# Attention with a mixture of experts on eight cores: the second pair of row maxima moved behind the second piece of scores

## The chip, the cores and the metric

The kernel runs on one Trainium2 chip, on 8 cores at once. Each core computes one of the 8 sequences by itself. The metric is the device time of the slowest core, in microseconds (us).

The engines of a core, as the profile names them: PE is TensorE (PEld its weight loads), DVE is VectorE, ACT is ScalarE, POOL is GpSimd, SP is SyncE, which issues the DMAs. Each runs its own list of instructions in order, and they are tied together by semaphores.

## The reference

What is computed, for x of 8 x 512 x 128, H = 16 heads of 64:

```python
qkv = layernorm(x) @ W_qkv + b_qkv                       # q, k, v: 8 x 512 x 16 x 64
scores = einsum('nqhd,nkhd->nhqk', q, k)
attention = softmax(scores / sqrt(64), axis=3)
out = einsum('nhql,nlhd->nqhd', attention, v)
x = x + out.reshape(n, l, 1024) @ W_out + b_out
x = x + experts(layernorm(x))   # top 2 of 8 experts (silu(g) * u, then down), and one shared expert
```

## The kernel before

Heads are taken in pairs, a pair is a unit: 8 units, u = 0 to 7 (`LAST` = 7). All products that need it are done in split precision: a value is kept as a high part, rounded, and a low part, the rest. The high part is written by ScalarE, the low part by VectorE or GpSimd.

For one unit:

- `pe_qk` computes q and k of two heads into `qk_bank` (two PSUM banks). ScalarE writes the high parts (`act_hi`, L643), VectorE the low parts (`dve_lo`, L704) into `nat`. The low part reads `qk_bank` again, so `qk_bank` is free only when `dve_lo` is done. `put` copies `nat` by DMA into `qk`, the form that the scores use.
- `pe_max` (L370) multiplies a 128-query tile j of both heads, high parts only, 64 rows of the array for each head: a **pair** of matmuls, one bank each. Pairs 0 and 2 go into `ox_bank`, 1 and 3 into `qk_bank` (`max_pair`). VectorE reduces each pair to row maxima (`dve_max`, L718, semaphore `s_mx`). The maxima are transposed (`pe_mt`, L380), turned into a row (`m_row`, L729) and put by DMA into `qk`, as the shift inside the exp.
- `pe_scores` (L414, L415) computes one of four **pieces** i of the scores: head h = i // 2, half i % 2, into one of two score buffers. ScalarE takes the exp twice (`act_exp`, L673 and L674: `e` and the high part `prob`), GpSimd forms the low part of the probabilities (`p_low`, L680).
- `pe_pv` (L426 to L428) multiplies the probabilities with v into the first half of `ox_bank`. VectorE normalises (`dve_norm`, L737 and L740). Then come the transposes of the result (`pe_ot`, L445), its high and low parts (L686, L698) and the product with the output weights.

These steps are interleaved over three units by hand. `pe_unit(u)`, for u = 1 to 5, takes the scores of unit u, the maxima of v = u + 1 and q and k of u + 2. Its order on TensorE: pairs 0 and 1 of v; scores piece 1 of u; the second head's pv of u - 1; scores piece 2; pairs 2 and 3 of v; scores piece 3; a chunk of the value projection (`pe_v`, L184 to L186, into `ox_bank`), which waits for the reduction of pair 2; pv of u, first head; q and k of u + 2; scores piece 0 of v. `pe_unit_last` (u = 6) has pairs 2 and 3 right behind scores piece 1, and its pair 3 waits for the reduction of pair 1 (`s_mx` at 4 * v + 2).

VectorE's order in `dve_unit(u)`: reduction of pairs 0 and 1; in u = 2 and 3 the low part of half the output weights (`wo_low`, L259); normalisation of u - 1; reduction of pairs 2 and 3; and the low parts. In the texts below the pairs 0, 1, 2, 3 are called first, second, third and fourth.

TensorE waits before pair 0 for the high parts of q and k of v and for the normalisation and the low part of an earlier unit (they free `ox_bank`), and before pair 1 for the low parts (`s_ql`, `s_kl`; they free `qk_bank`). Before scores piece 1 it waits for the exp of the piece two before it, and before pv for the low probabilities and for the reduction of pair 0 (`s_mx` at 4 * v + 1), which frees `ox_bank`.

After the attention follow a second layer norm, the router and nine experts (split weights come from `expert_hi` on ScalarE and `expert_lo`, L267, on GpSimd or VectorE).

Of the kernel before, what the change touches and what calls it, by code (L numbers as in the profile page):

```python
# [36 lines left out]
def build_program():  # L37
# [16 lines left out]
    with ctx:  # L54
# [12 lines left out]
        def wait(eng, s, n):  # L67
            if n > 0:
                eng.wait_ge(s, n)
# [108 lines left out]
        def put_count(u):  # L178

            return PUT * ((u + 1) // 2)  # L180
# [119 lines left out]
        def max_pair(u, j):  # L300

            if u == 0:
                return (s_bank[0], s_bank[1], qk_pair, qk_pair)[j]
            return (ox_pair, qk_pair)[j % 2]
# [8 lines left out]
        def piece(i):  # L313

            return i // 2, i % 2
# [25 lines left out]
        def pe_qk(pe, u):  # L341
            pe.wait_ge(s_wsp, u + 1 if u < FIRST else 4 if u < SECOND else 5)
            for s in range(2):
                w = wqk[:, u, s]
                if s == 1 and u > 1:
                    pe.wait_ge(s_mr, u + 1)
                split3(pe, qk_bank(u, s), w[:, 0], w[:, 1], xT_hi, xT_lo).then_inc((s_q, s_k)[s], 1)

        def pe_v(pe, i):
            hs, ts = v_chunk(i)  # L350
            cols = slice(hs.start * HD, hs.stop * HD)
            for j in range(VT):
                t = slice((ts.start + j) * P, (ts.start + j + 1) * P)
                last = split3(pe, v_bank(i)[:, j * VH * HD:(j + 1) * VH * HD], xT_hi[:, t], xT_lo[:, t],
                              wv[:, 0, cols], wv[:, 1, cols])
            last.then_inc(s_v, 1)
# [9 lines left out]
        def pe_max(pe, u, j):  # L366

            for h in range(2):
                hs = slice(h * HD, (h + 1) * HD)
                pe.matmul(max_pair(u, j)[:, h * L:(h + 1) * L], nat[hs, u % 2, 0, j * P:(j + 1) * P], nat[hs, u % 2, 2, :],  # L370
                          start=True, stop=True).then_inc(s_mm, 1)
# [6 lines left out]
        def pe_mt(pe, u):  # L378
            pe.wait_ge(s_mx, 4 * u + 4)
            pe.transpose(mt_at(u), mx[:, :, :], ident[:, :]).then_inc(s_mt, 1)  # L380
# [22 lines left out]
        def pe_scores(pe, u, i):  # L403
            h, half = piece(i)
            wait(pe, s_exp, 4 * u + i - 1)
            pe.wait_ge(s_put[h][u % 2], put_count(u))
            pe.wait_ge(s_mp[h], 16 * u)
            R = HD + 1
            tiles, qs = (range(HT * half, HT * (half + 1)), slice(0, L)) if u < LAST else (range(KT), HALF[half])
            for at, t in enumerate(tiles):  # L410
                ts = slice(t * P, (t + 1) * P)
                n = qs.stop - qs.start
                dst = s_bank[i % 2][:, at * n:(at + 1) * n]
                pe.matmul(dst, k1[:, u % 2, h, ts], q1[:, u % 2, h, qs], start=True, stop=False)  # L414
                last = pe.matmul(dst, k2[0:R, u % 2, h, ts], q2[0:R, u % 2, h, qs], start=False, stop=True)  # L415
            last.then_inc(s_sm, 1)

        def pe_pv(pe, u, h, qs, bank=o_bank, first=0):

            for q in qs:  # L420
                dst = bank[:, (q - first) * (HD + 1):(q - first + 1) * (HD + 1)]
                for t in range(KT):
                    hi = prob[:, 0, h, t, q * P:(q + 1) * P]
                    lo = prob[:, 1, h, t, q * P:(q + 1) * P]
                    v = v_hl[:, t, 2 * u + h, :]
                    pe.matmul(dst, hi, v[:, 0:HD + 1], start=(t == 0), stop=False)  # L426
                    pe.matmul(dst[:, 0:HD], hi, v[:, HD + 1:], start=False, stop=False)  # L427
                    last = pe.matmul(dst, lo, v[:, 0:HD + 1], start=False, stop=(t == KT - 1))  # L428
            return last

        def pe_pv_first(pe, u, h):
            for i in range(2):
                wait_low(pe, 4 * u + 2 * h + i)
            if h == 0:
                pe.wait_ge(s_vl, 2 * (u // 2) + 2)
            if (u, h) != (LAST - 1, 1):
                wait(pe, s_on, 2 * u + h)
# [4 lines left out]
        def pe_ot(pe, u):  # L442
            pe.wait_ge(s_on, 2 * u + 2)
            for t in range(KT):
                last = pe.transpose(ot_bank(u)[:, t * P:(t + 1) * P], o_at(u)[:, t, :], ident[:, :])  # L445
            last.then_inc(s_ot, 1)

        def pe_y(pe, u):
            pe.wait_ge(s_ol, u + 1)
            o = oT_at(u)  # L450
            last = split3(pe, x_bank[:, :], wo[:, u, 0], wo[:, u, 1], o[:, 0], o[:, 1], start=(u == KEPT), stop=(u == LAST - 1))
            if u >= KEPT:
                last.then_inc(s_y, 1)
# [53 lines left out]
        def pe_max_early(pe, u, v):  # L507

            pe.wait_ge(s_qh, v + 1)
            pe.wait_ge(s_kh, v + 1)  # L510
            pe.wait_ge(s_on, 2 * u - 1)
            if u == 1:
                pe.wait_ge(s_vl, 3)
            else:
                pe.wait_ge(s_ol, u - 1)
            pe_max(pe, v, 0)
            pe.wait_ge(s_ql, v + 1)
            pe.wait_ge(s_kl, v + 1)
            pe_max(pe, v, 1)

        def pe_max_late(pe, u, v):

            pe.wait_ge(s_on, 2 * u)
            pe_max(pe, v, 2)
            pe.wait_ge(s_mx, 4 * v + 2)
            pe_max(pe, v, 3)

        def pe_unit(pe, u):

            v, w = u + 1, u + 2  # L530
            pe_max_early(pe, u, v)
            pe_scores(pe, u, 1)
            pe.wait_ge(s_mx, 4 * v + 1)
            pe_pv_first(pe, u - 1, 1)
            pe_pv(pe, u - 1, 1, range(KT)).then_inc(s_pv, 1)
            pe_scores(pe, u, 2)
            pe_max_late(pe, u, v)
            pe_scores(pe, u, 3)
            pe.wait_ge(s_mx, 4 * v + 3)
            pe_v(pe, u + 2)  # L540
            pe_pv_first(pe, u, 0)
            pe_pv(pe, u, 0, range(HT))
            pe_mt(pe, v)
            pe_pv(pe, u, 0, range(HT, KT)).then_inc(s_pv, 1)
            pe.wait_ge(s_vl, u + 3)
            pe_ot(pe, u - 1)
            pe_qk(pe, w)
            pe_scores(pe, v, 0)

        def pe_unit_last(pe):  # L550

            u, v = LAST - 1, LAST
            pe_max_early(pe, u, v)
            pe_scores(pe, u, 1)
            pe.wait_ge(s_mx, 4 * v + 1)
            pe_max(pe, v, 2)
            pe.wait_ge(s_mx, 4 * v + 2)
            pe_max(pe, v, 3)
            pe_scores(pe, u, 2)
            pe.wait_ge(s_mx, 4 * v + 3)  # L560
            pe_pv_first(pe, u - 1, 1)
            pe_pv(pe, u - 1, 1, range(KT)).then_inc(s_pv, 1)
            pe_mt(pe, v)
            pe_scores(pe, u, 3)
            pe_ot(pe, u - 1)
            pe_pv_first(pe, u, 0)
            pe_pv(pe, u, 0, range(KT)).then_inc(s_pv, 1)
            pe_scores(pe, v, 0)
            pe.wait_ge(s_wo, 2)
            pe_y(pe, KEPT)  # L570
# [377 lines left out]
        with nc.Block() as block:  # L948
# [276 lines left out]
            def _(pe):  # L1225
# [9 lines left out]
                for u in range(1, LAST - 1):  # L1235
                    pe_unit(pe, u)
                pe_unit_last(pe)
                pe_tail(pe)

# [56 lines left out]
```

## Time and profile before

| | |
|---|---|
| median of 3 runs | 174.65 us (174.47 to 176.15) |
| the profiled execution | 174.9 us |
| its span on the slowest core (core 0) | 173.1 us |
| spans of the 8 cores | 170.8 to 173.1 us |
| granted TensorE clock, core 0, as a share of full speed | 0.981 |
| busy: PE, DVE, ACT, POOL | 93%, 70%, 69%, 66% |

The span runs from the first to the last instruction of the core; the time of the execution has some 1.8 us around it. The profile page gives busy times, the chain of work that ended last, and groups of instructions by line. The trace behind it gives the timeline of each engine. A row of a timeline has the start, the duration, engine, line, operation, output and input; in square brackets it shows how long the engine was idle before, and what released it ("issue" where nothing in the profile did). All rows are those of core 0. The attention of units 1 to 6 lies between about 33 and 102 us of the span; unit 4 begins at 70.5, unit 5 at 82.7, unit 6 at 94.9 (first pair on TensorE).

### The profile page before, as it was taken

The page shows a single profiled execution, that of the slowest core. Times are in us where ns is not written, and L with a number is a line of the kernel's source. Part 1 is how long each engine was busy: PE and PEld are TensorE (multiplying, and loading weights), DVE is VectorE, ACT ScalarE, POOL GpSimd, SP SyncE. Part 2 cuts the span into 40 slices and gives each one's busy share as a digit, 9 for nine tenths or more (in the row PEclk, how much of TensorE's full clock was granted, in tenths as well). Part 3 has the DMA queues.
Part 4 walks back from the last instruction along what each step waited for, and adds up shares of the span by engine and source line. Part 5 has one row for each costly group of instructions (what it writes and reads, how often), then busy time and mean ns, then how long its engine had stood idle before and what let it go on. Part 6 is the DMA issues. An engine that isn't in the chain of part 4 may idle for free.

```text
span 173.1 us, 3724 instructions; the slowest of 8 cores (170.8 to 173.1 us)
## 1 busy us (share of the span) xinstructions
PE 161.0 (93%) x1430; PEld 124.4 (72%) x1430; DVE 121.3 (70%) x206; ACT 119.2 (69%) x166; POOL 114.4 (66%) x80
## 2 busy tenths in 40 slices
PE   6989989899999989999999899799999999999982
PEld 6657577668568568568667488688988878877751
DVE  6576646767886986956867936545766988898571
ACT  3477965789896897899889876961566545565550
POOL 5159981996995986987987569790405554555671
PEclk9999969999999999999999999999999988999999
DMA  4891990591685676693793894300000000000001
GB/s 111 149 301 50 204 243 11 102 228 38 159 195 110 160 166 139 173 206 83 204 211 58 233 213 117 156 4 0 6 0 2 0 0 4 0 0 0 0 0 61
DMA packets 7777, 17.72 MB, mean 102 GB/s; under 512 B 1560, under 2 KB 2384, under 8 KB 7760
## 3 DMA queue, kind: packets, MB, share of 16 engines
q1 hardware_dynamic: 7760, 17.49, 41.7%
q8 instruction: 11, 0.18, 0.4%
q14 instruction: 6, 0.05, 0.1%
HBM read 6.18 MB, written 0.26 MB: 37 GB/s over the span
## 4 chain that ended last, share of the span: by engine, by line
PE 54%; DVE 15%; ACT 14%; issue 7%; SPq 4%; POOL 2%; DMA 1%; POOLq 1%; DVEq 0%; ACTq 0%
PE scores L186 5%; PE scores L184 5%; PE scores L185 5%; ACT e L673 5%; DVE nat L704 4%; PE scores L414 4%; ACT prob L674 4%; DVE mx L718 3%; PE ox_bank L184 3%; PE scores L415 3%; PE ox_bank L909 2%; PE ox_bank L186 2%; PE ox_bank L185 2%; PE qk_bank L335 2%; PE ox_bank L911 2%
## 5 line engine op out<-in xcount | busy, mean ns | idle before, releaser
L680 POOL TENSOR_TENSOR prob<-e,prob 128x1024 f16<-128x1024 f32 x29 | 62.5, 2154 | 19.6 <-ACT prob L674 19.3
L673 ACT ACTIVATE e<-scores 128x1024 f32<-128x1024 f32 x32 | 32.8, 1024 | 11.0 <-PE scores L415 6.3
L936 POOL TENSOR_TENSOR qk<-prob,qk 128x512 fp32r<-128x512 f32 x18 | 23.2, 1293 | 22.3 <-ACT qk L930 22.2
L674 ACT ACTIVATE prob<-scores 128x1024 f16<-128x1024 f32 x32 | 32.8, 1024 | 0.0
L414 PE MATMUL scores<-qk 128*128 128x512 f32 (+1 forms) x64 | 25.3, 403 | 0.2 <-DMA qk<-m_row 0.2
L415 PE MATMUL scores<-qk 65*128 65x512 f32 (+1 forms) x64 | 23.0, 368 | 0.0
L426 PE MATMUL ox_bank<-v_hl,prob 128*128 128x65 f16 x224 | 22.8, 193 | 0.0
L427 PE MATMUL ox_bank<-v_hl,prob 128*128 128x64 f16 x224 | 22.7, 195 | 0.0
L428 PE MATMUL ox_bank<-v_hl,prob 128*128 128x65 f16 x224 | 22.6, 192 | 0.0
L426 PEld LDWEIGHTS ox_bank<-v_hl,prob 128*128 128x128 f16 x224 | 20.5, 96 | 2.5 <-DVE mx L718 1.1
L718 DVE TENSOR_REDUCE mx<-ox_bank 128x2 f32<-128x1024 f32 x14 | 17.2, 1225 | 6.5 <-PE ox_bank L370 4.6
L427 PEld LDWEIGHTS ox_bank<-v_hl,prob 128*128 128x128 f16 x224 | 20.7, 97 | 0.1
L428 PEld LDWEIGHTS ox_bank<-v_hl,prob 128*128 128x128 f16 x224 | 20.8, 99 | 0.0
L1210 ACT ACTIVATE e<-scores 128x512 f32<-128x512 f32 x18 | 10.8, 598 | 12.9 <-PE scores L186 12.8
L718 DVE TENSOR_REDUCE mx<-qk_bank 128x2 f32<-128x1024 f32 x14 | 17.0, 1217 | 2.6 <-PE qk_bank L370 2.6
L414 PEld LDWEIGHTS scores<-qk 128*128 128x128 f32 x64 | 12.1, 189 | 6.9 <-issue 5.7
L184 PE MATMUL scores<-xT,w_exp 128*128 128x512 f32 x36 | 14.6, 404 | 0.0
L1110 DVE TENSOR_TENSOR e<-qk_bank,e 128x512 f32<-128x512 f32 x16 | 11.0, 687 | 4.8 <-ACT e L1210 3.6
L186 PE MATMUL scores<-xT,w_exp 128*128 128x512 f32 x36 | 14.3, 398 | 0.0
L185 PE MATMUL scores<-xT,w_exp 128*128 128x512 f32 x36 | 14.3, 397 | 0.0
L930 ACT ACTIVATE qk<-prob 128x512 fp32r<-128x512 f32 x18 | 11.3, 627 | 3.5 <-DVE prob L1116 2.7
L1116 DVE TENSOR_TENSOR prob<-scores,e 128x512 f32<-128x512 f32 x18 | 12.4, 691 | 1.5
(212 smaller groups left out, 387.9 us busy)
## 6 DMA issues: line engine op xcount, KB each, us to landing
qk<-nat SPq DMA_DIRECT2D x14, 384.0 KB, 4.1
qk<-nat SPq DMA_DIRECT2D x42, 128.0 KB, 3.8
raw<-experts SPq DMA_DIRECT2D x9, 384.0 KB, 3.6
raw<-wv SPq DMA_DIRECT2D x1, 512.0 KB, 6.1
raw<-wqk SPq DMA_DIRECT2D x1, 512.0 KB, 8.8
raw<-wo SPq DMA_DIRECT2D x1, 512.0 KB, 9.6
xn<-x SPq DMA_DIRECT2D x2, 128.0 KB, 2.2
raw<-wqk SPq DMA_DIRECT2D x2, 128.0 KB, 3.2
```

Source lines behind the costliest of these rows:

```text
L184: pe.matmul(out_ap, sta_hi, mov_hi, start=start, stop=False)
L185: pe.matmul(out_ap, sta_hi, mov_lo, start=False, stop=False)
L186: return pe.matmul(out_ap, sta_lo, mov_hi, start=False, stop=stop)
L414: pe.matmul(dst, k1[:, u % 2, h, ts], q1[:, u % 2, h, qs], start=True, stop=False)
L415: last = pe.matmul(dst, k2[0:R, u % 2, h, ts], q2[0:R, u % 2, h, qs], start=False, stop=True)
L426: pe.matmul(dst, hi, v[:, 0:HD + 1], start=(t == 0), stop=False)
L427: pe.matmul(dst[:, 0:HD], hi, v[:, HD + 1:], start=False, stop=False)
L428: last = pe.matmul(dst, lo, v[:, 0:HD + 1], start=False, stop=(t == KT - 1))
L673: act.activation(e32[:, i % 2, :], s_bank[i % 2][:, :], ACT.Exp, scale=SCALE)
L674: act.activation(prob_at(u, i, 0), by_tile(u, s_bank[i % 2][:, :]), ACT.Exp, scale=SCALE).then_inc(s_exp, 1)
L680: eng.tensor_tensor(prob_at(u, i, 1), by_tile(u, e32[:, i % 2, :]), prob_at(u, i, 0), ALU.subtract).then_inc(lows, 1)
L718: dve.reduce_max(out, max_pair(u, j)[:, :].rearrange("p (b k) -> p b k", b=2), AX.X).then_inc(s_mx, 1)
```

## The change

`pe_max_early` issued both of the first two pairs of unit v. Now it issues the first alone, and a new function `pe_max_second` holds the second with its two waits. It is called right behind `pe_scores(pe, u, 1)`, in `pe_unit` (u = 1 to 5) and in `pe_unit_last` (u = 6).

```diff
@@ -514,6 +514,9 @@
             else:
                 pe.wait_ge(s_ol, u - 1)
             pe_max(pe, v, 0)
+
+        def pe_max_second(pe, v):
+
             pe.wait_ge(s_ql, v + 1)
             pe.wait_ge(s_kl, v + 1)
             pe_max(pe, v, 1)
@@ -530,6 +533,7 @@
             v, w = u + 1, u + 2
             pe_max_early(pe, u, v)
             pe_scores(pe, u, 1)
+            pe_max_second(pe, v)
             pe.wait_ge(s_mx, 4 * v + 1)
             pe_pv_first(pe, u - 1, 1)
             pe_pv(pe, u - 1, 1, range(KT)).then_inc(s_pv, 1)
@@ -552,6 +556,7 @@
             u, v = LAST - 1, LAST
             pe_max_early(pe, u, v)
             pe_scores(pe, u, 1)
+            pe_max_second(pe, v)
             pe.wait_ge(s_mx, 4 * v + 1)
             pe_max(pe, v, 2)
             pe.wait_ge(s_mx, 4 * v + 2)
```

TensorE's instructions in a unit of `pe_unit`, from the second matmul of the first pair to the first matmul of pv. Rows with + are where they stand now, rows with - where they stood; the names behind "waits" are semaphores (`k_lo` and `q_lo` are the low parts, `maxed` the reductions, `o_norm` the normalisation):

```order
 L370 MATMUL ox_bank<-nat 128x512
+L414 MATMUL scores<-qk 128x512 [waits m_put0,put_odd0,exp_done]
+L415 MATMUL scores<-qk 128x512
+L414 MATMUL scores<-qk 128x512
+L415 MATMUL scores<-qk 128x512
 L370 MATMUL qk_bank<-nat 128x512 [waits k_lo,q_lo]
 L370 MATMUL qk_bank<-nat 128x512
-L414 MATMUL scores<-qk 128x512 [waits m_put0,put_odd0,exp_done]
-L415 MATMUL scores<-qk 128x512
-L414 MATMUL scores<-qk 128x512
-L415 MATMUL scores<-qk 128x512
 L426 MATMUL ox_bank<-v_hl,prob 128x65 [waits p_lo,o_norm,maxed]
```

The four score matmuls went in front of the second pair, and with them their waits in front of those for the low parts.

The same place in unit 6, where the third pair follows in place of pv:

```order
+L414 MATMUL scores<-qk 128x512 [waits m_put0,put_even0,exp_done]
+L415 MATMUL scores<-qk 128x512
+L414 MATMUL scores<-qk 128x512
+L415 MATMUL scores<-qk 128x512
 L370 MATMUL qk_bank<-nat 128x512 [waits k_lo,q_lo]
 L370 MATMUL qk_bank<-nat 128x512
-L414 MATMUL scores<-qk 128x512 [waits m_put0,put_even0,exp_done]
-L415 MATMUL scores<-qk 128x512
-L414 MATMUL scores<-qk 128x512
-L415 MATMUL scores<-qk 128x512
 L370 MATMUL ox_bank<-nat 128x512 [waits maxed]
```

Here the second and the third pair now stand next to each other. The orders on all other engines and the DMAs of every queue are as before; nothing is added or removed.

## Rows read from the trace of the kernel before

**Rows 1.** The page: the span, and section 4, the chain by engine
```profile
span 173.1 us, 3724 instructions; the slowest of 8 cores (170.8 to 173.1 us)
...
PE 54%; DVE 15%; ACT 14%; issue 7%; SPq 4%; POOL 2%; DMA 1%; POOLq 1%; DVEq 0%; ACTq 0%
```

**Rows 2.** Waits of TensorE: who <- for whom: us, times, longest us
```profile
PE qk_bank L370 <- DVE nat L704: 1.4, 5, 0.3
```

**Rows 3.** Timeline of TensorE, unit 4: start us, us, engine, line, op [idle <-releaser]
```profile
70.53 0.50 PE L370 MATMUL ox_bank<-nat 64*128 64x512 f32 x2
...
71.35 0.50 PE L370 MATMUL qk_bank<-nat 64*128 64x512 f32 x2 [0.33 <-DVE nat L704]
...
71.78 0.50 PE L414 MATMUL scores<-qk 128*128 128x512 f32 x1
...
72.81 0.10 PEld L426 LDWEIGHTS ox_bank<-v_hl,prob 128*128 128x128 f16 x1 [0.27 <-issue]
...
75.72 0.40 PE L370 MATMUL qk_bank<-nat 64*128 64x512 f32 x2
...
76.05 0.50 PE L414 MATMUL scores<-qk 128*128 128x512 f32 x1
...
77.24 0.39 PE L184 MATMUL ox_bank<-wv_s,xT 128*128 128x256 f32 x1
```

**Rows 4.** Timeline of VectorE, unit 4
```profile
71.16 1.23 DVE L718 TENSOR_REDUCE mx<-ox_bank 128x2 f32<-128x1024 f32 x1
...
72.30 1.22 DVE L718 TENSOR_REDUCE mx<-qk_bank 128x2 f32<-128x1024 f32 x1
...
74.49 0.18 DVE L737 RECIPROCAL rec<-ox_bank 128x4 f32<-128x4 f32 x1 [0.98 <-PE ox_bank L428]
...
75.96 1.23 DVE L718 TENSOR_REDUCE mx<-ox_bank 128x2 f32<-128x1024 f32 x1 [0.82 <-PE ox_bank L370]
```

**Rows 5.** Timelines of TensorE and VectorE, units 1 and 5
```profile
35.14 0.10 PEld L426 LDWEIGHTS ox_bank<-v_hl,prob 128*128 128x128 f16 x1 [0.46 <-DVE mx L718]
...
83.39 1.23 DVE L718 TENSOR_REDUCE mx<-ox_bank 128x2 f32<-128x1024 f32 x1
...
84.99 0.10 PEld L426 LDWEIGHTS ox_bank<-v_hl,prob 128*128 128x128 f16 x1 [0.28 <-issue]
```

**Rows 6.** Timelines of GpSimd, ScalarE, VectorE and TensorE, unit 3
```profile
59.94 2.13 POOL L680 TENSOR_TENSOR prob<-e,prob 128x1024 f16<-128x1024 f32 x1
...
60.28 1.02 ACT L673 ACTIVATE e<-scores 128x1024 f32<-128x1024 f32 x1 [0.42 <-PE scores L415]
...
60.72 1.90 DVE L259 TENSOR_TENSOR wo_s<-raw,wo_s 128x512 fp32r<-128x512 f32 x1
...
62.30 2.32 POOL L680 TENSOR_TENSOR prob<-e,prob 128x1024 f16<-128x1024 f32 x1 [0.23 <-ACT prob L674]
...
63.23 0.50 PE L370 MATMUL ox_bank<-nat 64*128 64x512 f32 x2 [0.46 <-DVE o_sb L740]
```

**Rows 7.** Timeline of TensorE, unit 6
```profile
96.11 0.50 PE L414 MATMUL scores<-qk 128*128 128x512 f32 x1
...
97.26 0.50 PE L370 MATMUL ox_bank<-nat 64*128 64x512 f32 x2
...
97.93 0.49 PE L370 MATMUL qk_bank<-nat 64*128 64x512 f32 x2 [0.17 <-DVE mx L718]
```

**Rows 8.** Timelines of GpSimd, VectorE and TensorE, end of unit 6 and tail
```profile
103.17 2.13 POOL L680 TENSOR_TENSOR prob<-e,prob 128x1024 f16<-128x1024 f32 x1 [1.64 <-ACT prob L674]
...
104.95 1.42 DVE L680 TENSOR_TENSOR prob<-e,prob 128x1024 f16<-128x1024 f32 x1
...
105.25 4.62 POOL L267 TENSOR_TENSOR w_exp<-raw,w_exp 128x768 fp32r<-128x768 f32 x2
...
108.96 1.98 DVE L680 TENSOR_TENSOR prob<-e,prob 128x1024 f16<-128x1024 f32 x1 [1.07 <-ACT prob L674]
...
111.56 0.66 PE L445 MATMUL qk_bank<-ident,o_sb 128*128 128x128 f32 x4 [1.05 <-DVE o_sb L740]
```

## The prediction

> **What bounds the kernel now.** I read the page first [rows 1]: one core's span is 173.1 us, and the chain that ended last is 54% TensorE, 15% VectorE and 14% ScalarE. So in the attention part no engine alone is the limit; the path changes engines several times in each unit. Then I read who waited for whom on TensorE. The row that belongs to this change is the second pair of maxima (`qk_bank`, L370): it waited five times for VectorE's last low part of k (L704), 1.4 us in all [rows 2]. The pair cannot start earlier, because it overwrites `qk_bank`, which L704 still reads. The scores of piece 1 stand behind it in TensorE's order and need nothing of L704, so they wait for nothing that concerns them. This is the cost that the new order can take away: 1.4 us, 0.8% of the span, and not more from this row.
>
> Whether it shortens the run is decided by what is late next. So I went through the timelines of all engines unit by unit (unit u is one turn of `pe_unit`, v = u + 1).
>
> **Unit 4, the plain case.** Before [rows 3]: first pair at 70.53, second pair at 71.35 after 0.33 us of waiting, and the first weight load of the probability-times-value products (L426, "pv" from here) at 72.81. VectorE [rows 4] reduces the first pair from 71.16 to 72.39 and the second from 72.30. pv waits for the first of these reductions.
>
> After the change TensorE runs first pair, four score matmuls, second pair, pv. The trace has no first pair with scores behind it in this place, so I bound the step: a pair with scores behind it takes 0.33 us (75.72 to 76.05, [rows 3]), and at most 0.43 us where the pair came out of a wait (71.35 to 71.78). Four score matmuls and the step to a pair take 1.15 us (96.11 to 97.26, [rows 7]). I take the lower end, since here the first pair doesn't come out of a wait. The second pair then starts at 70.53 + 0.33 + 1.15 = 72.01, after L704 is long done, and TensorE is free for pv at 72.34 (72.54 with the upper end twice). The reduction of the first pair isn't touched: it ends at 71.16 + 1.23 = 72.39, and a waiting TensorE instruction follows a reduction after 0.05 us (75.96 + 1.23 = 77.19, L184 at 77.24, [rows 3, 4]). So pv starts at 72.44, held now by VectorE and no longer by TensorE: **0.37 us earlier** (0.27 with the upper end).
>
> Is this passed on? The normalisation (L737, 74.49) had 0.98 us idle ahead of it, waiting for pv, and the third reduction (75.96) 0.82 us, waiting for the third pair [rows 4]. The value product L184 at 77.24 waits for that reduction. All of them follow pv, so all come 0.37 us earlier, if VectorE is free. The second reduction does get later: its pair ends at 72.01 + 0.50 = 72.51, and a reduction follows a pair after 0.07 us, so it starts at 72.58 in place of 72.30, **0.28 us later**, and ends near 73.80. The normalisation would now start at 74.12, so 0.3 us of cover is left. Nothing else in this unit waits for the second reduction but the fourth pair, which comes over 1 us later.
>
> **Unit 5** is the same with 84.99 for pv, and 83.39 + 1.23 + 0.05 = 84.67 for its new start [rows 5]: **0.32 us**.
>
> **Unit 1** has no wait for L704. Its pv already starts on the first reduction: 0.46 us idle, released by `mx` L718, at 35.14 [rows 5]. TensorE's order doesn't matter there: **0**.
>
> **Units 2 and 3** have one more operation on VectorE, the low half of the output weights (L259), between the second reduction and the normalisation. In unit 3 the third pair waited 0.46 us for that normalisation (PE L370 at 63.23), so VectorE's chain is the path and TensorE's gain ends in this wait [rows 6]. Would L259 get later with the second reduction? It starts at 60.72 but takes 1.90 us. GpSimd's subtraction (L680, 59.94, 2.13 us) ends at 62.07, and L259 ends at 62.62, 0.55 us behind it; 512 values for each of the lanes need about that. So L259 stands still until GpSimd is done, and starting it 0.28 us later costs nothing. The cover is over 1 us wide (60.72 to 62.07). Unit 2 has the same pattern. Gain **0**, loss **0**. The exp of piece 1 does start earlier: ScalarE was idle 0.42 us before it, waiting for the scores (60.28), and this goes, but nothing in these units waits for it.
>
> **Unit 6** has its own order (`pe_unit_last`): the third and fourth pair come right behind the scores, and the fourth waits for the second reduction, already 0.17 us before (97.93, [rows 7]). Here the second reduction is on TensorE's path. It gets 0.28 us later, as in unit 4, so the fourth pair and all behind it on TensorE do too. By `act_exp`, ScalarE's exp of piece 2 waits for pv, and GpSimd was idle 1.64 us, released by that exp. From there the chain runs without slack [rows 8]: GpSimd L680 at 103.17, VectorE's L680 (104.95) and the two expert subtractions of GpSimd (105.25, 4.62 us, to 109.87), VectorE's next L680 (108.96, but it ends at 110.94, 1.07 us after GpSimd), the normalisation, and TensorE's transposes at 111.56, which had waited 1.05 us. **Loss 0.28 us** (0 to 0.3).
>
> **Sum.** -0.37 - 0.32 + 0.28 = -0.41 us. The instructions, their number and durations stay the same, no DMA moves, and the router and the experts behind the attention only shift. The profiled execution took 174.9 us (span 173.1), so it would take 174.5; the median of the runs is 174.65, 0.25 us below the profiled one, so I forecast **174.2 us**.
>
> **A rule weighed.** In unit 3 GpSimd's L680 for piece 1 started at 62.30, 0.23 us after the one for piece 0 had ended, because ScalarE's exp was late [rows 6]. With exp 0.42 us earlier it is ready at 61.88, before 62.07, and GpSimd could go on without a gap, ahead of the waiting L259. The row that is nearest says it does not: at 105.25 GpSimd went on to its next instruction with no gap while VectorE's L680 waited since 104.95; VectorE's ended at 106.37, 1.07 us after GpSimd's previous one (103.17 + 2.13 = 105.30), and GpSimd's pair took 4.62 us [rows 8]. VectorE came first. The Trainium skill ("SBUF — State Buffer", section "SBUF: two separate sides") says that VectorE, with two SBUF inputs, and GpSimd share a port pair that is locked for a whole instruction, and that whoever starts first has it while the other blocks. By that rule alone a GpSimd instruction that is ready at once could take the pair again, which speaks against this change; by the row it doesn't.
>
> **The rivals.**
> - *The whole wait is gained.* If pv isn't held by the first reduction, and L259's stretch is looser than I read it, all five waits of [rows 2] go: -1.4 us, 173.2. For it: the waits are real and ScalarE gains 0.4 us per unit. Against it: 63.23 waited for VectorE, not for TensorE.
> - *Nothing is passed on.* pv or ScalarE is caught again within units 4 and 5 (by the late second reduction, of which only 0.3 us is cover), and unit 6's 0.28 us stays: 174.9. For it: the small cover. Against it: 0.98 and 0.82 us idle on VectorE [rows 4].
> - *Slower, by GpSimd.* In units 2 and 3 GpSimd takes the port again before L259. Each time L259 ends a whole L680 later, 2.14 us, and the normalisation and the third pair with it: -0.41 + 2 x 2.14 = +3.9 us, 178.5. It decides as soon as piece 1's exp ends before GpSimd is done with piece 0, which the change brings about in both units. Against it stands the row at 105.25.
>
> **Chances and range.** Forecast as worked out 0.50; whole wait 0.15; nothing passed on or a small loss 0.20; GpSimd 0.07; else 0.08. About 1% (1.75 us) is what a measurement of this kernel can tell from no change. The first three all lie within it. Faster by more needs over 1.75 us, more than [rows 2] holds: 0.07. Slower by more is the GpSimd rival and part of the rest: 0.10. Same: 0.83. The range goes from the whole wait gained, 173.2, to nothing gained with the 0.28 us loss and some spread between runs, 175.2.
>
> **What would show it.** Right: no wait for L704 before the second pair; pv in units 4 and 5 idle shortly before its start, released by `mx` L718; the second reduction with its own short idle time; the third pair of units 2 and 3 still waiting about 0.8 us (0.46 and the TensorE time gained) for the normalisation; the fourth pair of unit 6 waiting longer for the second reduction. Wrong: L259 near 4 us in unit 2 or 3, or a pv of unit 4 that starts as late after its first pair as before (2.28 us).

## The result and the profile after

| | before | after |
|---|---|---|
| median of 12 runs each, side by side | 174.68 us | 176.26 us |
| lowest to highest | 174.21 to 178.17 | 174.34 to 177.56 |
| ratio, 95% interval | | 1.0062, 1.0032 to 1.0093 |
| span of the profiled execution, slowest core | 173.1 us | 174.7 us |
| span, fastest core | 170.8 us | 170.9 us |

Some executions of every kernel here have one die or both at a lower granted clock, or take over 1.5% longer than the fastest; ratios and counts leave them out.

176.26 us lies outside the range that was forecast (173.2 to 175.2), and above the time of before, where a gain was forecast (174.2). The last row of the table says where to look: the fastest core is as fast as before. First the page of after, its span, granted clock (a digit for each fortieth of the span) and chain by engine:

```profile
span 174.7 us, 3724 instructions; the slowest of 8 cores (170.9 to 174.7 us)
...
PEclk9999987999999999999999999999999999999999
...
PE 68%; DVE 11%; ACT 7%; issue 5%; DMA 4%; POOL 2%; POOLq 1%; SPq 0%; DVEq 0%; ACTq 0%
```

and the spans of its cores:

```profile
core: us from the first to the last instruction, mean granted TensorE clock
core 0: 174.7 us, clock 0.990
...
core 2: 170.9 us, clock 0.997
...
core 5: 173.8 us, clock 0.990
core 6: 170.9 us, clock 1.000
```

**The changed part.** Every core's trace gives a clean measure of it. I take the start of the reduction of a unit's first pair (71.16 in [rows 4]) and measure from unit to unit; the last piece goes from unit 6 to the normalisation (L737, 110.87 in the trace of before) that ends the wait of TensorE in [rows 8]. Medians over the 8 cores, us:

| kernel | unit 1 | 2 | 3 | 4 | 5 | 6 and on | sum |
|---|---|---|---|---|---|---|---|
| before | 12.25 | 12.30 | 12.73 | 12.20 | 12.15 | 15.37 | 77.02 |
| after | 12.36 | 12.30 | 12.72 | 11.94 | 11.89 | 15.75 | 76.97 |

The sums (medians of the cores' own sums) are 0.05 us apart, and within one of these two profiles the cores differ by 0.15 us at most. So units 4 and 5 gained 0.26 each, unit 1 lost 0.11, unit 6 lost 0.38, and the changed stretch as a whole neither gave nor took anything that a run could show. Unit 4 on TensorE and its weight loads, to be read against [rows 3]:

```profile
72.92 0.50 PE L370 MATMUL ox_bank<-nat 64*128 64x512 f32 x2
73.35 0.19 PEld L414 LDWEIGHTS scores<-qk 128*128 128x128 f32 x1 [0.24 <-issue]
...
74.50 0.50 PE L370 MATMUL qk_bank<-nat 64*128 64x512 f32 x2
74.93 0.10 PEld L426 LDWEIGHTS ox_bank<-v_hl,prob 128*128 128x128 f16 x1 [0.24 <-DVE mx L723]
```

and on VectorE, against [rows 4] (lines behind L560 have moved down by 5: L723 was L718, L742 was L737):

```profile
73.56 1.23 DVE L723 TENSOR_REDUCE mx<-ox_bank 128x2 f32<-128x1024 f32 x1
75.07 1.23 DVE L723 TENSOR_REDUCE mx<-qk_bank 128x2 f32<-128x1024 f32 x1 [0.28 <-PE qk_bank L370]
76.61 0.18 DVE L742 RECIPROCAL rec<-ox_bank 128x4 f32<-128x4 f32 x1 [0.32 <-PE ox_bank L428]
...
78.09 1.23 DVE L723 TENSOR_REDUCE mx<-ox_bank 128x2 f32<-128x1024 f32 x1 [0.84 <-PE ox_bank L370]
```

The wait for L704 is gone, and pv comes 2.01 us after the first pair, in place of 2.28. The profile names the reduction (`mx` L723) as what released pv, but that had ended at 73.56 + 1.23 = 74.79, 0.14 us earlier; what pv stood behind was the second pair. Each of the two pairs now takes 0.43 us to the next instruction (72.92 to 73.35, 74.50 to 74.93). The second reduction has an idle time of its own, 0.28 us, and starts 1.51 us after the first, not 1.14.

Unit 3, GpSimd, VectorE and TensorE, against [rows 6]:

```profile
62.34 6.78 POOL L685 TENSOR_TENSOR prob<-e,prob 128x1024 f16<-128x1024 f32 x3
...
63.51 1.51 DVE L259 TENSOR_TENSOR wo_s<-raw,wo_s 128x512 fp32r<-128x512 f32 x1
...
65.63 0.50 PE L370 MATMUL ox_bank<-nat 64*128 64x512 f32 x2 [0.74 <-DVE o_sb L745]
```

GpSimd now runs three subtractions without a gap, as the rival said. But L259 ends at 65.02, 0.55 us after the first of them (62.34 + 2.13 = 64.47). VectorE came ahead of the second subtraction, and the three took 6.78 us where three alone take 3 x 2.13 = 6.39. It is so in units 2 and 3 on all 8 cores: L259 ends 0.55 us behind GpSimd and takes 1.57 us at most. TensorE's gain has become a longer wait of the third pair, 0.74 us for 0.46.

Unit 6 on TensorE, against [rows 7]:

```profile
98.36 0.51 PE L370 MATMUL qk_bank<-nat 64*128 64x512 f32 x2
98.72 0.49 PE L370 MATMUL ox_bank<-nat 64*128 64x512 f32 x2
100.20 0.50 PE L370 MATMUL qk_bank<-nat 64*128 64x512 f32 x2 [0.98 <-DVE mx L723]
```

The fourth pair waits 0.98 us for the second reduction, where it waited 0.17, and stands 0.35 us later in its unit. The chain of [rows 8] carries this on to the same transposes:

```profile
105.45 2.13 POOL L685 TENSOR_TENSOR prob<-e,prob 128x1024 f16<-128x1024 f32 x1 [2.29 <-ACT prob L679]
107.54 4.60 POOL L267 TENSOR_TENSOR w_exp<-raw,w_exp 128x768 fp32r<-128x768 f32 x2
...
110.97 2.26 DVE L685 TENSOR_TENSOR prob<-e,prob 128x1024 f16<-128x1024 f32 x1 [1.08 <-ACT prob L679]
...
113.83 0.66 PE L445 MATMUL qk_bank<-ident,o_sb 128*128 128x128 f32 x4 [1.33 <-DVE o_sb L745]
```

**The 1.6 us** between the two slowest spans lie outside the changed stretch. The reduction of unit 1's first pair starts at 33.86 on core 0 before, and at 36.17 after: 2.31 us later, ahead of the first changed instruction. The stretch takes 77.01 and 76.98 us on these two cores. What follows it takes 62.24 us before and 61.53 after, since cores 0 to 3 of before had a granted clock of 0.81 for some 7 us there, with TensorE busy throughout (core 0; the columns are explained below):

```profile
140.00:142.00 2.00, 2.00 (x10) 1.65 (x9) 1.58 (x3) 1.12 (x2) 0.66 (x1) 0.81 0.00 0
```

Together 2.31 - 0.03 - 0.71 = 1.57 us. So the profile of before hid 0.7 us of the difference in the start. On core 2 of after unit 1 starts at 32.51, 3.66 us ahead of core 0. Two things differ between these cores. The first split of the weights (L248 on ScalarE), core 0 and core 2 of after:

```profile
8.18 0.42 ACT L248 ACTIVATE wqk_s<-raw 128x256 fp32r<-128x256 f32 x1 [1.77 <-DMA raw<-wqk]
```

```profile
6.03 0.41 ACT L248 ACTIVATE wqk_s<-raw 128x256 fp32r<-128x256 f32 x1
```

The two small loads of `wqk` took 6.4 us to land on core 0 and 3.1 on core 2 (medians of the two). And core 0's granted clock, from 22 to 30 us (columns: stretch and its length, busy us and count of PE, PEld, DVE, ACT and POOL, then the clock as a share of full speed, the DMA share and GB/s):

```profile
22.00:24.00 2.00, 1.68 (x9) 1.01 (x7) 0.75 (x1) 1.58 (x3) 2.00 (x3) 1.00 1.06 254
24.00:26.00 2.00, 1.38 (x8) 1.41 (x9) 1.61 (x2) 1.68 (x3) 1.77 (x2) 0.75 0.90 199
26.00:28.00 2.00, 2.00 (x9) 1.68 (x9) 0.00 (x0) 1.19 (x2) 1.87 (x1) 0.50 0.95 246
28.00:30.00 2.00, 2.00 (x8) 1.30 (x8) 1.82 (x2) 0.00 (x0) 0.00 (x0) 0.90 0.19 70
```

The clock is at its lower level, 1.2 GHz, for about 3 us. TensorE had been idle 0.94 us shortly before, ahead of the first value product. Cores with this low clock alone start unit 1 at 33.95 to 33.98 (cores 7 and 1), some 1.45 us after core 2; core 0 has both. Core 0 of before had the low clock too (0.57 between 22 and 26 us), but not the late weights (first split at 5.95).

### The profile page after: what moved, and what is told of

It reads as the page before. It is cut to its first block, busy times and chain, and to the rows that moved or that the text cites. A ratio compares the mean times of both kernels' runs of the same rounds, so it can differ in the third digit from the quotient of the medians.

```text
span 174.7 us, 3724 instructions; the slowest of 8 cores (170.9 to 174.7 us)
## 1 busy us (share of the span) xinstructions
PE 160.3 (92%) x1430; PEld 123.3 (71%) x1430; DVE 121.5 (70%) x206; ACT 119.2 (68%) x166; POOL 114.9 (66%) x80
## 4 chain that ended last, share of the span: by engine, by line
PE 68%; DVE 11%; ACT 7%; issue 5%; DMA 4%; POOL 2%; POOLq 1%; SPq 0%; DVEq 0%; ACTq 0%
PE scores L414 7%; PE scores L415 5%; PE scores L186 5%; PE scores L184 5%; PE scores L185 5%; DMA raw<-wqk 4%; DVE mx L723 3%; PE ox_bank L184 3%; PE ox_bank L370 3%; PE qk_bank L370 3%; PE ox_bank L426 3%; ACT prob L679 3%; PE ox_bank L427 3%; PE ox_bank L428 3%; PE ox_bank L914 3%
## 5 line engine op out<-in xcount | busy, mean ns | idle before, releaser
L723 DVE TENSOR_REDUCE mx<-ox_bank 128x2 f32<-128x1024 f32 x14 | 17.1, 1224 | 6.6 <-PE ox_bank L370 4.6
L723 DVE TENSOR_REDUCE mx<-qk_bank 128x2 f32<-128x1024 f32 x14 | 17.1, 1220 | 3.8 <-PE qk_bank L370 3.8
L184 PE MATMUL scores<-xT,w_exp 128*128 128x512 f32 x36 | 14.3, 397 | 0.0
L186 PE MATMUL scores<-xT,w_exp 128*128 128x512 f32 x36 | 14.1, 391 | 0.0
L185 PE MATMUL scores<-xT,w_exp 128*128 128x512 f32 x36 | 14.0, 389 | 0.0
```

What stands on the lines that cost most here:

```text
L184: pe.matmul(out_ap, sta_hi, mov_hi, start=start, stop=False)
L186: return pe.matmul(out_ap, sta_lo, mov_hi, start=False, stop=stop)
L723: dve.reduce_max(out, max_pair(u, j)[:, :].rearrange("p (b k) -> p b k", b=2), AX.X).then_inc(s_mx, 1)
```

## The experiments

The question was twofold. Does the late start belong to the changed program, or is it the chance of an execution? And what in units 1 to 6 makes the gain and the loss? Each run is compared with the kernel before on the same chip; three chips were used, one for the two unchanged copies, units 1 to 5 alone and unit 6 alone, one for the pair in the middle, units 4 and 5 alone and the hold, and one for the rest. Which chip the first comparison had is not on record.

**Two copies, unchanged.** The edit is none: the kernel before and the changed kernel as programs of their own, side by side.

> The kernel before, unchanged, as a second program beside itself. Profile of after: the slowest core (174.7 us) starts the reduction of unit 1's first pair 3.6 us later than the fastest core, and 2.3 of that is there before 10 us, where its first weights (raw from wqk) landed 6.4 us after their issue, against 3.2 us on core 0 before. Nothing that was changed lies there. Theory 1 (the late landing is the chance of an execution, whatever the program): this copy has late starts in some runs too, and the copy of the changed kernel no more often; ratio here within 0.5% of 1. Theory 2 (the late landing belongs to the changed program): this copy stays near 174.6 us, few runs over 175.5. Both: the stretch from unit 1's first reduction to the last full-head normalisation (33.86 to 110.87) stays at 77.0 us.

> The changed kernel again, on the same chip as the others of this call. Theory 1 (late landing by chance): ratio within 0.5% of 1, as the copy of before. Theory 2 (the late landing belongs to the changed program): ratio 1.005 to 1.01 again, most runs over 175.5 us, with cores at 173.8 to 174.9 us whose first weights landed late. Both: the stretch from unit 1's first reduction to the last full-head normalisation is 77.0 us as before, made of -0.27 and -0.22 in units 4 and 5, +0.36 behind the first reduction of unit 6, and +0.08 in unit 1.

Before again: ratio 0.9999 (0.9968 to 1.0029), stretch 77.01. After again: 1.0004 (0.9966 to 1.0042), stretch 76.95, unit 6 15.76. The 1.0062 did not come back, while the times of the units did, to 0.03 us. In the profile of the copy of before, core 6 split its first weights at 8.02 and ended at 174.2 us; so the kernel before has such starts too.

**A third time.** Again without an edit, on another occasion.

> The changed kernel a third time, on another occasion. In the first comparison most of its executions had a core 2.5 us or more above the undisturbed span (171.0), in the second 3 of 10. Late starts by chance: the share is again near that of the kernel before (about 1 execution in 10 to 20), ratio within 0.4% of 1. Late starts belonging to the changed program: most executions above 175.5 us, ratio 1.005 or more. Both: stretch 76.97 us, undisturbed cores at 171.0 us.

> The kernel before as a second program, beside the one above, to show how far two copies of one program differ on this occasion: ratio within 0.3% of 1, stretch 77.0 us.

After: 0.9983 (0.9947 to 1.0019), stretch 76.95. Before: 0.9993 (0.9965 to 1.0021), stretch 77.03; two of its cores got their weights late, core 5 like core 0 above:

```profile
7.95 0.42 ACT L248 ACTIVATE wqk_s<-raw 128x256 fp32r<-128x256 f32 x1 [1.81 <-DMA raw<-wqk]
```

I count the executions in which the slowest core lay more than 2.5 us above the undisturbed one (the lower quarter of all cores, 171.0 to 171.1), which is more than either delay alone makes: changed kernel 9 of 11 in the first comparison, 3 of 10 and 0 of 10 in the repeats; the kernel before, with its copies, 13 of 103 in the repeats. The same program that had 9 of 11 had 3 of 20 later, so the long executions don't belong to the program alone. Why 9 of 11 were long the first time (the occasion, or the chip) stays open.

Something else does go with the program in these counts. A core whose clock was at its lower level once, for about 3 us, has a mean granted clock of 0.99 or less. With the new order in unit 6 that holds for 90 of 328 cores (27%): 22 to 34% in each of the first comparison, its two repeats and the run with unit 6 alone. In all other kernels it holds for 172 of 1224 (14%), 10 to 18% in each. The profiles show two places. Most of these falls come at 22 to 25 us, ahead of everything that was changed (9 of 32 profiled cores with the new order in unit 6, 8 of 64 without), so the order doesn't explain them. But two of those 32, and none of the 64, have the fall in unit 6, right behind the wait of the fourth pair, as core 7 of the run with unit 6 alone (the pair in TensorE's timeline, and the two microseconds behind it with a clock of 0.50):

```profile
96.87 0.55 PE L370 MATMUL qk_bank<-nat 64*128 64x512 f32 x2 [1.00 <-DVE mx L723]
```

```profile
98.00:100.00 2.00, 2.00 (x18) 1.38 (x17) 1.08 (x1) 0.05 (x1) 1.78 (x1) 0.50 0.99 223
```

Its unit 6 took 17.26 us, 1.5 more than on the other cores, and so did that of core 5 in the third profile of the changed kernel. That the longer wait brings the clock down more often is a rival that no run here tests; two cases are few.

**Units 1 to 5 alone.**

```diff
@@ pe_unit_last of the changed kernel
             pe_max_early(pe, u, v)
+            pe_max_second(pe, v)
             pe_scores(pe, u, 1)
-            pe_max_second(pe, v)
```

> Only units 1 to 5 have the new order; unit 6 has the old one (its second pair in front of the scores). If the loss in unit 6 is what eats the gain of units 4 and 5: the stretch from unit 1's first reduction to the last full-head normalisation gets 0.35 us shorter than before, 76.6 us on every core. If the loss behind unit 6's first reduction has another cause (the shift of units 4 and 5 collides with the DMA queue of SyncE, which is busy from 94.90 to 101.91 without a gap), it stays at 77.0. The time of the execution follows the start: theory 1 (chance) 0.2% below before, theory 2 (late landing belongs to every program whose TensorE list differs) 0.3 to 0.6% above.

Stretch 76.58 (76.46 to 76.62 over the cores), unit 6 back at 15.38, ratio 0.9972 (0.9937 to 1.0007). The first part of the expectation holds: unit 6 eats the gain, and the DMA queue does not. In unit 6 of this run the fourth pair waits 0.19 us for the second reduction, as before (core 1):

```profile
96.89 0.50 PE L370 MATMUL qk_bank<-nat 64*128 64x512 f32 x2 [0.19 <-DVE mx L723]
```

**Unit 6 alone.**

```diff
@@ pe_unit of the changed kernel
             pe_max_early(pe, u, v)
+            pe_max_second(pe, v)
             pe_scores(pe, u, 1)
-            pe_max_second(pe, v)
```

> Only unit 6 has the new order; units 1 to 5 have the old one. If the second reduction being 0.25 to 0.3 us later delays all behind it: the stretch from unit 1's first reduction to the last full-head normalisation gets 0.35 us longer, 77.35 us on every core. If the loss came from elsewhere, 77.0. The fourth pair of unit 6 waits longer for the second reduction than the 0.17 us before. Execution: theory 1 (chance) 0.2% above before.

Stretch 77.38 (on core 7, whose clock fell at 97 us, 78.89), unit 6 15.75, all other units as before; ratio 1.0027 (0.9988 to 1.0066). VectorE and TensorE in unit 6, core 1:

```profile
95.61 1.23 DVE L723 TENSOR_REDUCE mx<-qk_bank 128x2 f32<-128x1024 f32 x1 [0.26 <-PE qk_bank L370]
```

```profile
96.89 0.50 PE L370 MATMUL qk_bank<-nat 64*128 64x512 f32 x2 [0.98 <-DVE mx L723]
```

**The second pair in the middle of the scores**, in units 1 to 6. This gives the second reduction its pair in time, but keeps the pair alone between score matmuls.

```diff
-        def pe_scores(pe, u, i):
+        def pe_scores(pe, u, i, between=None):
...
                 last = pe.matmul(dst, k2[0:R, u % 2, h, ts], q2[0:R, u % 2, h, qs], start=False, stop=True)
+                if at == 0 and between is not None:
+                    pe_max_second(pe, between)
...
-            pe_scores(pe, u, 1)
-            pe_max_second(pe, v)
+            pe_scores(pe, u, 1, v)
```

> In units 1 to 6 the second pair stands between the two tiles of scores piece 1: two score matmuls, pair, two score matmuls. The second reduction then gets its pair about 0.5 us earlier than in the changed kernel, before the first reduction has ended. If unit 6's loss comes from the late second reduction: unit 6 (its first reduction to the last full-head normalisation) is back at 15.4 us (15.75 with the new order), the second reduction follows the first after 1.14 us without idle time, and the stretch is 76.6. If the loss comes from TensorE's own steps (a lone pair takes 0.43 us where a pair behind a pair takes 0.33): it stays near 15.7. Units 4 and 5 in both cases near 11.92, or up to 0.1 more if splitting the scores costs a step.

| kernel | unit 1 | 2 | 3 | 4 | 5 | 6 and on | sum |
|---|---|---|---|---|---|---|---|
| in the middle | 12.53 | 12.31 | 12.72 | 12.05 | 12.01 | 15.37 | 76.98 |

Unit 6's loss is gone: it came from the late second reduction, not from TensorE's own steps. The sum missed its 76.6, though, by the other half of the question: splitting costs in units 1, 4 and 5, 0.11 to 0.17 us each against the changed kernel. The steps of unit 6, core 1, show it:

```profile
93.22 0.50 PE L370 MATMUL ox_bank<-nat 64*128 64x512 f32 x2
93.65 0.50 PE L414 MATMUL scores<-qk 128*128 128x512 f32 x1
...
94.31 0.51 PE L370 MATMUL qk_bank<-nat 64*128 64x512 f32 x2
94.74 0.50 PE L414 MATMUL scores<-qk 128*128 128x512 f32 x1
...
95.41 0.49 PE L370 MATMUL ox_bank<-nat 64*128 64x512 f32 x2
```

```profile
93.85 1.23 DVE L723 TENSOR_REDUCE mx<-ox_bank 128x2 f32<-128x1024 f32 x1
94.99 1.22 DVE L723 TENSOR_REDUCE mx<-qk_bank 128x2 f32<-128x1024 f32 x1
```

The reductions are back to back, 1.14 us apart. From the first to the third pair TensorE takes 0.43 + 0.66 + 0.43 + 0.67 = 2.19 us, where the changed kernel has 98.72 - 96.81 = 1.91 us (core 0), and yet unit 6 loses nothing. Ratio 0.9993 (0.9964 to 1.0023).

**Units 4 and 5 alone.** The new order where it gains.

```diff
@@ pe_unit of the changed kernel; pe_unit_last in its old order
             pe_max_early(pe, u, v)
+            if u < 4:
+                pe_max_second(pe, v)
             pe_scores(pe, u, 1)
-            pe_max_second(pe, v)
+            if u >= 4:
+                pe_max_second(pe, v)
```

> The new order in units 4 and 5 alone. If the effects of the units just add, as the per-unit times of the runs before suggest (unit 1 +0.10, units 2 and 3 0, units 4 and 5 -0.28 and -0.26, unit 6 +0.38): the stretch is 77.02 - 0.54 = 76.48 us, unit 1 is back at 12.25. If unit 1's loss is made good again by later waits: 76.58, as with units 1 to 5. Execution: 0.3% below before, with the spread of the starts on top.

Units 12.24, 12.30, 12.73, 11.92, 11.89, 15.39, stretch 76.48: the effects of the units add. The 76.58 of the other theory is excluded. Ratio 0.9962 (0.9928 to 0.9996).

**The start.** The loads behind the first weights are held back, in the kernel before.

```diff
@@ SyncE, kernel before
+                sp.wait_ge(s_wr[0], 16)
                 sp.dma_start(raw_v, wv_in).then_inc(s_wr[2], 16)
```

> The kernel before, but SyncE waits for the first weights (wqk of pair 0) before it issues the load of wv and all later ones. In the profiles so far 9 of 48 cores got the first weights 1 to 2 us late, and they are among the slowest cores. If the core's own later loads take the bandwidth from the first: no core has its first split of the weights (L248) after 6.5 us, and few spans are above 172.5 (those with a low clock at 22 to 27 us). If the delay comes from the other cores' reads or lies ahead of the DMA engines: late landings stay as frequent. Either way the held loads land later; wv is needed at 10.5 us, and if it lands after that every core gets up to 1 us longer.

No core split its first weights after 6.39 us, and none of the 8 spans lies above 171.5. In the ten profiles without the hold, 17 of 80 cores split them at 6.9 us or later (more than the expectations count). This fits the idea that the core's own later loads delay the first, but doesn't show it: in two of those ten profiles, the second and the third of the changed kernel, no core was that late either. Ratio 0.9996 (0.9962 to 1.0029): the time of the slowest core didn't follow. The low clock stays: 8 of 64 cores have a mean of 0.99 or less, as with the kernel before beside it (26 of 208). And on core 3 the value weights (wv) were waited for, 0.33 us.

**Both together.** Units 4 and 5 alone, and the hold.

> The new order in units 4 and 5 alone, and the loads behind the first weights held until these have landed. Stretch 76.48 us, undisturbed cores at 170.6 us, as without the hold. If the hold keeps the first weights from landing late (L248 started by 6.39 us on all 8 cores of the run with the hold alone, after 6.5 us on 11 of the other 64 or so): fewer cores above 171.6 us and a ratio of 0.994 to 0.997. If not: the ratio of the version without it, 0.996, or worse where the later loads come too late.

Ratio **0.9950 (0.9923 to 0.9976)**, median 173.87 against 174.65 us, stretch 76.47, and again no late weights (6.44 us at the latest); wv was waited for up to 1.10 us. It has the lowest ratio of all, and its interval lies below 1. Its lead over units 4 and 5 alone (0.9962) and over the changed kernel of the same occasion (0.9983, 0.9947 to 1.0019) is inside the intervals; against the changed kernel, the stretch shows it on every core (76.57 us at most, where that has 76.91 at least). What is left above the undisturbed core is the low clock, on cores 0 and 7:

```profile
core 0: 172.2 us, clock 0.990
core 1: 170.4 us, clock 1.000
...
core 6: 170.5 us, clock 1.000
core 7: 171.9 us, clock 0.990
```

## Why the prediction was wrong

**What bounds the kernel** was read rightly for the stretch that changes: the five waits for L704 vanished, and were worth far less than their 1.4 us.

**The step that failed is the upper end of the range.** "Nothing gained with the 0.28 us loss and some spread between runs, 175.2": the loss alone gives 174.93, so the spread was a term of 0.27 us, taken from one profiled core and three run times. The profiles show two delays ahead of unit 1 that come and go from core to core: 1.45 us for the low clock, and 0.9 to 2.2 us for late first weights. The time is that of the worst of eight cores, and a core with both, like core 0 of after, ends at 174.7 us where an undisturbed one ends at 171.0. I never compared the eight cores of the profile of before at one and the same instruction: they start unit 1 between 32.32 and 33.86 us, 1.5 us apart. Of the three comparisons of the changed kernel this was the outlier; the other two gave 174.70 and 174.55, inside the range. That most executions had such a core in the first comparison could not have been read from the profile, and its cause stays open.

**The gain failed too,** and the repeats do not save it: the forecast moved by -0.41 us, the stretch by -0.05. That the repeats came out inside the range is no credit to the sum. Unit by unit:

**Units 4 and 5** (forecast -0.37 and -0.32, measured -0.26 each). The mechanism was right. The mis-sized term is the step of a lone pair: I took 0.33 us, "since here the first pair doesn't come out of a wait", and it is 0.43 us behind scores as it is behind a wait. The 0.33 that I read in [rows 3] belongs to a pair that stands directly behind another pair, which is the row ahead of it in the trace of before:

```profile
75.39 0.50 PE L370 MATMUL ox_bank<-nat 64*128 64x512 f32 x2
75.72 0.40 PE L370 MATMUL qk_bank<-nat 64*128 64x512 f32 x2
```

The end that I put aside gave 0.27. pv is then held by TensorE itself and not by the reduction: 70.53 + 0.43 + 1.15 + 0.43 = 72.54, that is 2.01 us after the first pair, as measured.

**Unit 1** (forecast 0, measured +0.11). The same term, and a step that was left out. Two pairs behind each other took 0.66 us to the scores before; apart they take 0.86. Before, the end of the reduction let pv start 1.88 us after the first pair (33.26 to 35.14), and TensorE had 0.46 us to spare. Now TensorE's own steps, 0.43 + 1.13 + 0.43 us, reach beyond that: pv comes 1.99 us after the first pair.

```profile
35.56 0.51 PE L370 MATMUL ox_bank<-nat 64*128 64x512 f32 x2 [0.68 <-DVE o_sb L745]
...
37.55 0.10 PEld L426 LDWEIGHTS ox_bank<-v_hl,prob 128*128 128x128 f16 x1 [0.25 <-DVE mx L723]
```

I had said that TensorE's order doesn't matter there. The steps of unit 4 added up for unit 1 give 1.81 us with the lower end and 2.01 with the upper, on either side of 1.88; that sum was not made.

**Units 2 and 3** (forecast 0, measured 0.00 and -0.01). Right, with L259 ending 0.55 us after GpSimd, and 0.74 us of wait at the third pair (about 0.8 was named).

**Unit 6** (forecast +0.28, measured +0.38). Right in its mechanism, and shown from three sides: with the old order in unit 6 it is gone, with the new order there alone it stands by itself, and with the pair in time for its reduction it is gone again. The size is once more the lone pair: the second reduction is 0.34 us late, not 0.28.

**The sum** was -0.41; the measured terms add up to +0.11 - 0.26 - 0.26 + 0.38 = -0.03, and the stretch measured as a whole to -0.05. The chances held a slip: the first three, which all lie within 1%, add up to 0.85, not to the 0.83 given for no change.

**The rivals.** The whole wait gained: excluded, units 1 to 5 together give 0.44 us (77.02 to 76.58). Nothing passed on: its number, 174.9, is about as near to the kernel as repeated as my 174.2, but its mechanism is not what happened, since units 4 and 5 did pass their gain on. GpSimd taking the port: didn't happen in any unit, though its condition, subtractions without a gap, came true. **The rule** of the Trainium skill ("SBUF — State Buffer", section "SBUF: two separate sides"), that whoever starts first holds the port pair for its whole instruction, agrees with the trace: L259 ended 0.55 us after GpSimd's running instruction each time. VectorE, which had been waiting, came ahead of GpSimd's next one, in units 2 and 3 on all 8 cores.

## What to carry to other kernels

A wait on the chain is worth only what remains when the next constraint is put in its place, and a moved instruction also moves its result: ask in every unit who waits for that result, since one unit with another order can pay back what the others gain. Here an order chosen unit by unit gave 0.5 us where the same order everywhere gave nothing. Before forecasting a time on eight cores, compare all cores at one early instruction; where they are 1.5 us apart before the changed part begins, a comparison of whole runs hardly shows a change below that, while the stretch between two fixed instructions, core by core, shows 0.1 us.

## What the runs showed that I had not expected

- A pair of 64-row matmuls takes 0.33 us (up to 0.36) when another pair stands directly before or behind it without a wait between them, and 0.43 us when it stands alone before a 128-row matmul. Four score matmuls and the step to a pair take 1.10 to 1.15 us. Setting two pairs apart thus costs 0.2 us of TensorE's time or more.
- The same program's cores start 0.9 to 2.2 us late when their first 128 KB loads land late (3.1 or 6.4 us in the two cores shown); it met 17 of 80 cores. With the core's own later loads held back none of 16 cores was that late (6.44 us at most), which suggests that these had a part in it; two profiles without the hold had none either.
- A low clock at 22 to 28 us, for about 3 us, costs 1.45 us. It came and went from core to core under one and the same instruction stream, after a TensorE idle time of 0.95 us that the cores with the full clock have as well.
- Cores with such a fall of the clock were about twice as frequent (27% against 14%) in the kernels with the new order in unit 6, whose fourth pair waits 0.98 us. In two profiled cores the fall came right behind this wait and cost 1.5 us. The cause is not shown.
